# A graph network's attention end: normalising a chunk in the round of its own sums

### Which function is being tuned?

```
# 3125 nodes x 128 features, 100000 edges (src, dst), sorted by dst
x  = layernorm(x + attention(x, edges))        # segment softmax, alpha-weighted sum
h  = relu(relu([x[src], x[dst]] @ Wm1 + bm1) @ Wm2 + bm2)
agg = segment_mean(h @ Wm3 + bm3, dst)
u  = relu([x, agg] @ Wn1 + bn1) @ Wn2 + bn2
out = layernorm(x + (x + u))
```

### Which lines change?

In ScalarE's round c the normalisation and the x1T copy are those of chunk c, not of chunk c-1, and the normalisation stands behind the first parts of the pairs of chunk c-2. In VectorE's round c the factors are those of chunk c, behind the tables of chunk c-2.

```diff
@@ ScalarE
                     act.activation(T.std[:, bs], T.den[:, bs], ACT.Sqrt).then_inc(std_ready, 1)
-                if 1 <= c <= CH:
-                    act.wait_ge(factors_ready, c)
-                    for b in chunk(c - 1):
-                        last = act.activation(xn[:, b, :], xn[:, b, :], ACT.Identity, bias=T.std[:, b:b + 1], scale=T.den[:, b:b + 1])
-                    last.then_inc(rows_ready, 1)
                 for g in pairs_of(c - 2):
...
+                if c < CH:
+                    act.wait_ge(factors_ready, c + 1)
+                    for b in chunk(c):
+                        last = act.activation(xn[:, b, :], xn[:, b, :], ACT.Identity, bias=T.std[:, b:b + 1], scale=T.den[:, b:b + 1])
+                    last.then_inc(rows_ready, 1)
                 for n in NODES_AT[c] if c < len(NODES_AT) else ():
                     nodes_of(n)
-                if 1 <= c <= CH:
-                    a, z = chunk(c - 1)[0] * BLK, (chunk(c - 1)[-1] + 1) * BLK
-                    act.wait_ge(x_turned, c)
+                if c < CH:
+                    a, z = chunk(c)[0] * BLK, (chunk(c)[-1] + 1) * BLK
+                    act.wait_ge(x_turned, c + 1)
                     act.activation(T.x1T[:, a:z], psX[:, 0:z - a], ACT.Copy).then_inc(x_copied, 1)
@@ VectorE
                 if c < CH:
                     sums(c)
-                if 1 <= c <= CH:
-                    factors(c - 1)
                 for g in pairs_of(c - 2):
                     tables(g)
+                if c < CH:
+                    factors(c)
                 if c == CH - 1:
                     copy_products(0, EARLY)
```

### What does the profiler show before the change?

The page is one execution under the profiler, slowest core; times in us unless marked ns, Lnnn a source line. Parts: engine busy times, 40 slices in busy tenths (PEclk is TensorE's granted clock), DMA queues, the critical chain, the costliest instruction groups (busy, mean ns, idle before and its releaser), DMA issues.

```text
span 2114.4 us, 52410 instructions
## 1 busy us (share of the span) xinstructions
PE 1711.5 (81%) x15382; PEld 1488.1 (70%) x15382; DVE 1595.5 (75%) x3352; ACT 1301.9 (62%) x2361; POOL 1166.0 (55%) x1198
## 2 busy tenths in 40 slices
PE   5788887887778768888888889888888888888887
PEld 3567776777676557777777778777777777777774
DVE  6999998888876657777767767767776777776677
ACT  6146777787886646666656655656565665665564
POOL 4045667676760265555555566555556555556640
PEclk9999999999997889999999999999999999999998
DMA  4034556676672443333333333333333333333331
GB/s 101 20 73 94 102 104 119 120 121 118 120 116 53 138 119 109 109 107 107 107 101 109 109 105 110 106 105 106 107 108 109 109 109 105 105 107 108 108 86 31
DMA packets 141999, 216.65 MB, mean 102 GB/s; under 512 B 27997, under 2 KB 96849, under 8 KB 141914
## 3 DMA queue, kind: packets, MB, share of 16 engines
q0 software_dynamic: 49632, 123.31, 22.6%
q1 hardware_dynamic: 89128, 90.73, 18.4%
q10 hardware_dynamic: 3154, 1.60, 0.4%
HBM read 166.19 MB, written 10.28 MB: 83 GB/s over the span
## 4 chain that ended last, share of the span: by engine, by line
PE 49%; issue 10%; another core or an unknown queue 2%; ACT 2%; DVE 1%; ACTq 0%; DMA 0%; SPq 0%; DVEq 0%
PE ps L1357 11%; PE ps L1363 10%; PE ps L1358 9%; PE ps L1337 8%; PE psA L1375 4%; PE ps L1332 4%; PE ps L1342 2%; ACT h_hi L1409 1%; PE ps L1093 0%; ACT h L1413 0%; DVE x L1174 0%; ACT h L1417 0%; PE ps L1101 0%; DVE stats L1183 0%
## 5 line engine op out<-in xcount | busy, mean ns | idle before, releaser
L1310 POOL DMA_INDIRECT ga<-table_a,idx x784 | 777.7, 992 | 540.0 <-PE ps L1363 184.4
L1413 ACT ACTIVATE h<-ps 128x512 bf16<-128x512 f32 x392 | 233.9, 597 | 488.5 <-PE ps L1363 295.8
L1357 PE MATMUL ps<-wm_hi,h_hi 128*128 128x256 f32 x1568 | 428.1, 303 | 99.0 <-issue 71.3
L1485 DVE SCALAR_TENSOR_TENSOR rest<-ps,h 128x512 f32<-128x512 f32 x392 | 269.3, 691 | 241.3 <-ACT h L1413 203.7
L1358 PE MATMUL ps<-wm_lo,h_hi 128*128 128x256 f32 x1568 | 404.1, 288 | 39.9 <-issue 39.8
L658 POOL DMA_INDIRECT head_n<-scr_eye,row_at x250 | 303.3, 1213 | 228.3 <-issue 223.2
L1357 PEld LDWEIGHTS ps<-wm_hi,h_hi 128*128 128x128 f32 x1568 | 302.3, 193 | 158.6 <-issue 107.2
L1358 PEld LDWEIGHTS ps<-wm_lo,h_hi 128*128 128x128 f32 x1568 | 303.0, 193 | 63.8 <-issue 63.5
L1363 PE MATMUL ps<-wm_hi,h_lo 128*128 128x256 f32 x1568 | 276.9, 288 | 54.9 <-issue 52.1
L1490 DVE TENSOR_TENSOR h<-rest,h 128x512 bf16<-128x512 f32 x392 | 269.3, 687 | 46.9 <-issue 26.7
L1479 DVE SCALAR_TENSOR_TENSOR h_lo<-ps,h_hi 128x512 fp32r<-128x512 f32 x392 | 262.8, 690 | 24.0 <-ACT h_hi L1409 13.5
(11 more groups left out here) (212 smaller groups left out, 2496.4 us busy)
## 6 DMA issues: line engine op xcount, KB each, us to landing
dstb<-scr_dst SPq DMA_DIRECT2D x196, 126.0 KB
cnt<-stage SPq DMA_DIRECT2D x125, 195.3 KB
cnt<-stage SPq DMA_DIRECT2D x125, 109.9 KB
ga<-table_a,idx POOLq DMA_INDIRECT x784
bw<-table_b SPq DMA_DIRECT2D x196, 63.0 KB
table_b<-cnt SPq DMA_DIRECT2D x12, 336.0 KB
head_n<-scr_eye,row_at POOLq DMA_INDIRECT x250
table_a<-upper SPq DMA_DIRECT2D x12, 224.0 KB
```

Source lines behind the costliest of these rows:

```text
L1310: pool.indirect_dma_start(ga[:, u, k, :], None, table_a, bass.IndirectOffsetOnAxis(ap=idx[:, u, k:k + 1], axis=0)).then_inc(gathered[u][k] ...
L1357: pe.matmul(ps2[q][:, t % 2, :], hi, w_hi[:, k, :], start=False, stop=True, skip_group_check=True)
L1485: dve.scalar_tensor_tensor(rest1[:, u % 2, 2 * q:2 * q + 2, :], ps2[q][:, :, :], 0.0, h2[0][:, u % 2, 2 * q:2 * q + 2, :], ALU.max, ALU.su ...
```

### How fast was the old version?

| what | value |
|---|---|
| median of 3 runs | 2108.68 us (2106.03 to 2110.29) |
| the profiled execution | 2116.28 us, its span 2114.4 us |
| PE, DVE, ACT, POOL busy | 81%, 75%, 62%, 55% of the span |
| first and last VectorE factors (L1006) | 661.8 and 722.1 us |
| starts of the x1T copies (L880), chunks 0 to 8 | 665.55, 675.36, 684.51, 690.55, 698.17, 706.01, 713.70, 719.65, 724.43 us |
| three early products (L752), PE | 716.07 to 718.75 us |
| ACT waits on POOL's L671, 630 to 740 us | 10.5 us, 13 times |
| PE waits on ACT's normalisation L867, 630 to 740 us | 5.0 us, 3 times |
| last x1T x weight products end | 735.4 us |

### Faster or slower?

Change in run time: +1.4%.

The change made the kernel slower: 2137.48 us median of 4 runs (2136.24 to 2138.37), against 2107.66 us (2106.03 to 2110.29, 4 runs) before, +29.8 us, a ratio of 1.014 with a 95% interval of 1.0122 to 1.0157. The forecast was 2122 us, with 2128 as its upper end: slower was right, the size was less than half. The profiled executions are 2116.28 us (span 2114.4) and 2138.37 us (span 2136.5).

What follows compares the result with a forecast made beforehand. The prediction took TensorE to bound the stage up to about 682 us, then a ring of VectorE and ScalarE. Losses of 10, 2 to 3 and about 1 us, some 13.5 in all, on 2107.66 us gave 2122 us, range 2111 to 2128.

Steps and rivals of the forecast that it cites:

- Slower, by a ring through TensorE: Attention end, one x1T copy to the next: 8.4 us with one pair, about 9.5 with two, mean 9.0; slower, chance 0.8.
- a pair's products at 1.99 us and a chunk's sums at 1.49 us: TensorE's table products and sums of a chunk, claimed at 1.99 and 1.49 us within the 8.4 us from copy to copy.
- The forecast's 13.5 us: Attention end: total predicted loss, some 13.5 us, with nothing hiding it because the message stage starts only afterwards.
- Five rounds lose 10 us: Middle rounds of the attention end: 9.0 us a chunk against 7.0 before, so five rounds lose 10 us.
- the early products in the last of them 2 to 3: Chunk 7's transposes stand behind three early update products (2.7 us) that wait for the last chunk's sums: +2 to 3 us.
- the last round 1: The last round of the attention end was claimed to add about 1 us.
- A gain of 1.20 us a round, if no ring closes: VectorE's 1.20 us waits for ScalarE's first part vanish, about 7 us in some six rounds: 2102 us; faster, chance 0.1.
- TensorE at 245 ns a matmul sets the pace up to 682 us: Opening of the stage, from 655 to about 682 us: TensorE, at 245 ns a matmul, was claimed to set the pace.

### Why was the prediction right in direction and half the size?

**The main cause.** Moving the x1T copy into a chunk's own round closes a ring: ScalarE's copy, the second bf16 part of a pair two chunks back, GpSimd's difference, the third part, the root, the first part of the next pair, VectorE's difference, and then TensorE's products, next sums and transposes, and the next copy. TensorE, which works in order, stood idle in it seven times for VectorE's difference, 25.8 us in all; in the kernel before that wait does not appear. With the copy alone put back by one round, and all else of the change kept, the kernel lost only 6.7 us against the kernel before, instead of 29.8 (23.7 in a second measurement, each on its own chip). And half of the stage's loss is not the ring's length at the full clock but the clock that TensorE falls to in these waits: with matmuls that nobody reads put into the waits, and all else of the change kept, the kernel lost 12.3 us.

**Slower, by a ring through TensorE: right.** The forecast added it up from the durations of its pieces: 8.4 us for a chunk with one pair, 9.5 with two, of which 4.0 on TensorE. Outside TensorE, with two pairs, it measured 5.37 us. With TensorE kept at the full clock it turned in 8.4 us a chunk, where 9.0 were forecast, against 7.3 in the second trace of the kernel before.

**The step that failed: a pair's products at 1.99 us and a chunk's sums at 1.49 us.** These were durations at a granted clock of 2.4 GHz, taken from a round without a long wait of TensorE, and put into a ring that makes it wait 2.85 us and 4.4 us in turn. Behind the six such waits ahead of a whole pair the same products took 3.29 to 3.78 us, and the sums of a chunk 2.4 and 2.7 in two rounds of three. The first trace of the kernel before already had such rounds. Here the sixteen matmuls of two pairs, 3.72 us at the full clock, come behind a wait of 3.06 us:

```profile
705.09 0.89 PE L765 MATMUL psX<-ident,x 125*128 125x125 f32 x3 [3.06 <-ACT x L867]
706.55 6.36 PE L775 MATMUL psC<-cnt,x1T 128*125 128x256 f32 x16 [0.57 <-ACT x1T L880]
```

After the change, in the turn from 687.65 to 699.69 us, the TensorE part was 6.67 us instead of the 3.68 that it takes with the waits filled. Chunks 2 to 7 took 10.8 us each, not 9.0. By the stage in the traces, from the first copy to the last node products, the kernel before takes 64.3 us (its second trace), the change with TensorE kept busy 77.6, the change 91.9: 13.3 us for the ring, the new orders and the ends of the stage, and 14.3 us for the clock, counted against a TensorE that is never idle for long. The forecast's 13.5 us was, in total, the first of the two alone.

The Trainium skill, "TensorE: Matmul & The Clock Gate", Part 1, has a rule that the forecast's sum did not use: "the default state is throttled, and activity releases the throttle." The traces agree: a granted clock of 0.74 from 680 to 740 us with the waits, 1.00 with them filled, and every pair's products of the latter at 1.99 us. The kernel before, with fewer waits, had 0.85 there in its second trace.

**Five rounds lose 10 us, the early products in the last of them 2 to 3, the last round 1: mis-sized both ways, and the sum near 13.3 us by luck.** At the full clock the five rounds, the early products among them, lost 42.2 - 36.6 = 5.7 us and not 12 to 13. The ends were underrated. The opening, from the first copy to chunk 2's, took 13.1 us instead of 12.0. From chunk 7's copy to chunk 8's it is 7.5 us instead of 4.8, and from there to the last node products 14.8 instead of 10.9, most of it because the last products start 4.0 us behind the copy instead of 0.3, waiting for VectorE's difference (9.4 and 15.6 us at the clock that the change gets).

**A gain of 1.20 us a round, if no ring closes: it did not come.** The forecast named it, some 7 us, and did not count it in its sum: VectorE's wait of 1.20 us for ScalarE's first part, which stood behind a normalisation. Once the ring closes, that wait is bounded by ScalarE's entry into the round; it rose from 12.0 us (second trace of the kernel before) to 42.1, in nine waits each. With the orders alone (first parts ahead of the normalisation, tables ahead of the factors), and nothing moved to another round, it did fall, to 6.6 us, but the kernel lost 12.1 us: the normalisation that the orders push back fed the transposes of the same round, and TensorE waited 17.8 us for it. The costs do not add: the orders with the earlier normalisation but the old copy cost 6.7 us, less than the orders alone. So how much of the 13.3 us is the ring and how much the orders is not separated.

**TensorE at 245 ns a matmul sets the pace up to 682 us: those 245 ns were an accident.** A second trace of the same kernel had the granted clock at 0.91 from 660 to 680 us, not 0.52, and reached chunk 2 8.6 us sooner. It then took 7.3 us a chunk instead of 7.0, so its stage ended 7.2 us sooner, at 728.2 instead of 735.4. The first pair of traces, whose stage ends differ by 21.6 us, hides that much of the loss.

**What stays open.** With the table products one chunk later on TensorE the wait for VectorE's difference was gone and the middle rounds fell from 10.8 to 8.4 us, but the opening grew by 6.4 us, and the kernel was still 21.7 us slower than before. Its stage was 6 us shorter than the change's on the same chip, and the stage of the messages behind it 6 us longer; no run says why. How much of the clock's 14 us falls to each wait wasn't separated. The loss measured 29.8 us on one chip and 23.7 on another; no run says why.

### What carries over to other kernels?

Taking work off a chain by moving its consumer one round earlier can close a longer ring through an engine that works in order: before moving it, follow the buffer that each engine must get back before it may go on, around all engines, and look whether that return now lies in the same round. When such a ring leaves TensorE idle, cost its matmuls at the low clock as well, from rows that stand behind waits of like length (here 3.8 us instead of 2.0 for eight). And compare stages by more than one trace, because the clock of the opening alone was worth 7 us.

### What was unexpected in the hardware?

TensorE's granted clock fell behind waits of 2.85 us: from 693 to 698 us after the change it was 0.50, the level of 1.2 GHz, and the products took 3.77 us instead of 1.99. In the first trace of the kernel before the products of two pairs took 5.41 us instead of 3.72 behind a wait of 1.61 us, while with the orders alone a pair's products behind a wait of 1.66 us took 1.99. The same opening, with TensorE busy for 18.9 and 18.0 of 20 us, ran at 0.52 in one execution of the kernel before and at 0.91 in another.

VectorE's division of a chunk (L991, both tensors in SBUF) took 1.52 to 1.78 us for three blocks in the first trace of the kernel before where GpSimd's difference ran beside it, and 0.88 us for every chunk of three after the change, where they no longer overlap. The Trainium skill, "SBUF — State Buffer", section "SBUF: two separate sides", describes an exclusive lock between GpSimd and VectorE instructions with two SBUF inputs, and these durations agree. The division is thus 0.6 to 0.9 us shorter in those rounds, and the loss is measured with that; whether it shortened any round no run shows. VectorE's timeline in the kernel before, with GpSimd at work from 691.87 to 693.03, and then after the change:

```profile
692.04 1.66 DVE L991 SCALAR_TENSOR_TENSOR x<-acc,den,x 125x128 f32<-125x128 f32 x3
```

```profile
694.17 0.88 DVE L991 SCALAR_TENSOR_TENSOR x<-acc,den,x 125x128 f32<-125x128 f32 x3
```
